# A two-layer transformer on one core: stage setups moved into the stages, feed-forward weights split during layer two's attention, four buffers of gathered expert rows

## The chip, the core and the metric

The kernel runs on one core of a Trainium2 chip. The metric is the device time of one execution, in microseconds (us). The engines are TensorE (PE in the rows, PEld for its weight loads), VectorE (DVE), ScalarE (ACT), GpSimd (POOL) and SyncE (SP), which here only issues transfers. Each engine runs its own list of instructions in order and waits on semaphores for the others.

## What is computed

Two layers over 16 x 256 tokens of width 256. Layer one is a cross-attention with 16 heads and a mixture of 16 experts, of which each token takes four. Layer two is a cross-attention over the batch and a gated feed-forward network.

```python
x = x + L0_xattn(layernorm(x), ctx, ctx, mask, Wq, bq, Wk, bk, Wv, bv, Wo, bo)
x = x + L0_ffn(layernorm(x), router_w, router_b, gate_up, gate_up_bias, down, down_bias)
x = x + L1_xattn(layernorm(x), ctx, ctx, Wq, bq, Wk, bk, Wv, bv, Wo, bo)
x = x + L1_ffn(layernorm(x), w_gate, w_up, w_down)

# L0_ffn: four experts of 16 per token
topv, topi = top_k(logits, 4); topw = softmax(topv)
gate = minimum(gu[..., ::2], 7.0); up = clip(gu[..., 1::2], -7.0, 7.0)
act = (up + 1.0) * gate * sigmoid(gate * 1.702)
out = einsum('te,teh->th', scores, act @ down + down_bias)

# L1_ffn: h = silu(x @ wg.T) * (x @ wu.T); out = h @ wd.T, integer weights scaled by 1/127
```

## The kernel before

The kernel is four stages, each a block (or two) in which every engine has its list; a block ends in a barrier of all engines. Products are taken in float16 parts: a weight or an activation is split into a high part (ACT) and a low part, the rest (DVE), and three products replace one.

**Attention** (`attention`, used twice). A setup block (line 201) loads the four weight matrices and splits them, loads biases, masks (layer one only) and constant key and query rows, works out `bo + bv @ Wo`, and, with masks, a flag that says whether any entry is masked. In layer two it also loads the tables `slots` and `weights` (lines 217, 218) that say which four expert rows belong to a token and with which weights: 16 loads of 512 pieces of 16 bytes each. Behind its barrier follows the main block (line 367). It works on 16 units of 256 tokens in a software pipeline: iteration u runs from -5 on, and in it the 16 heads k = 0 to 15 are passed through. In iteration u, POOL converts the context of unit u+4 (lines 447, 449) and, in layer two, gathers the expert rows of unit u+5 (line 457: eight indirect transfers); DVE adds those rows to x (`add_expert`) and takes the statistics of unit u+4, POOL and ACT normalize it (lines 463 to 471, 571); PE projects Q, K and V of unit u+3 (line 790), takes the scores of unit u+2 (line 872) and the transposed scores, exponentials and values of unit u, and DVE takes row maxima (line 715). The second half of the heads of unit u-1 is turned at k=4; DVE inverts the sums at k=5 (`invert`, line 600) and multiplies at k=6 (`weigh`, line 605), behind that head's row maxima; PE turns the product at k=7 (line 909).

In layer one the same loop also routes: it picks four experts for each token, writes the token's number to its place in the table `row_tokens` (POOL, line 428), and stores normalized rows in `moe_rows`. Between the iterations it splits the weights of experts 0 to 7, one at the end of each of the iterations -5 to 2 (`EXPERT_AT`, `expert_high`, `expert_low`); ACT issues the loads (two raw buffers, line 1643), of experts 0 and 1 before the loop.

**Experts** (`routed_experts`). After a short block of counting, 80 tiles of 256 slots. SP loads a tile's list of tokens (line 1113), eight tiles ahead; POOL copies it (line 1157) and gathers the rows (line 1162, two transfers) three tiles ahead into two buffers; PE transposes them (line 1281), takes gate and up products (1296) and, two steps later, the down product (1311). Experts 8 to 15 are split in the first 16 steps, loaded by ACT from the block's start on. SP stores the weights table at step 0 (line 1127) and the slots table at step 9 (line 1134), each as 4096 pieces of 16 bytes.

**Feed-forward** (`gated_ffn`). A setup block (line 1362) loads the integer weights, splits them in six parts (ACT lines 1386 and 1382, DVE 1404), works out whether any low part is nonzero, and loads the first two x units; then eight units of 512 tokens, which begin with the statistics of x (line 1550).

What sets the order is the code: each engine's list is written in the order of these loops, and there is no scheduler.

## Time and profile before

| | |
|---|---|
| median of 3 runs | 1565.19 us (1552.47 to 1570.16) |
| the profiled execution | 1560.43 us, of which the span of the trace is 1558.5 |
| PE / DVE / ACT / POOL busy | 74% / 60% / 48% / 53% |
| mean granted clock | 0.909 |
| layer one's attention, experts, layer two's attention, feed-forward | about 0 to 503, 503 to 975, 975 to 1377, 1377 to 1558 |

Times in the rows are microseconds from the start of the span. A row of the timeline has its start, its duration, the engine, the line of the code, the operation, what is written from what is read, and in brackets how long the engine had been idle before it and whose end or transfer released it. SPq, ACTq and POOLq rows are issues of transfers.

### The profile page before, as it was taken

The page shows a single profiled execution, that of the slowest core. Times are in us where ns is not written, and L with a number is a line of the kernel's source. Part 1 is how long each engine was busy: PE and PEld are TensorE (multiplying, and loading weights), DVE is VectorE, ACT ScalarE, POOL GpSimd, SP SyncE. Part 2 cuts the span into 40 slices and gives each one's busy share as a digit, 9 for nine tenths or more (in the row PEclk, how much of TensorE's full clock was granted, in tenths as well). Part 3 has the DMA queues.
Part 4 walks back from the last instruction along what each step waited for, and adds up shares of the span by engine and source line. Part 5 has one row for each costly group of instructions (what it writes and reads, how often), then busy time and mean ns, then how long its engine had stood idle before and what let it go on. Part 6 is the DMA issues. An engine that isn't in the chain of part 4 may idle for free. (4 is left out here: it accounts for less than half of the span.)

```text
span 1558.5 us, 35113 instructions
## 1 busy us (share of the span) xinstructions
PE 1159.3 (74%) x11011; PEld 865.5 (56%) x11012; DVE 936.0 (60%) x2206; ACT 746.1 (48%) x1455; POOL 821.9 (53%) x984
## 2 busy tenths in 40 slices
PE   0678889999860376799999997026788878818997
PEld 0356666666540265688887886014566666614555
DVE  3687778888630374566665664136787777435662
ACT  2256666776640154455555553013555555634442
POOL 4222447666575464567776773477676662004442
PEclk9899999999975698999999999567999999959999
DMA  5443243332110547233333343534454442131321
GB/s 157 109 109 83 76 76 80 87 83 55 44 29 9 74 139 137 78 107 105 107 106 106 103 106 84 104 107 136 131 148 138 135 129 72 33 103 55 109 78 55
DMA packets 146544, 147.39 MB, mean 95 GB/s; under 512 B 47912, under 2 KB 122200, under 8 KB 146392
## 3 DMA queue, kind: packets, MB, share of 16 engines
q1 hardware_dynamic: 119792, 95.31, 21.5%
q0 software_dynamic: 17920, 37.84, 9.9%
q10 hardware_dynamic: 8704, 12.58, 2.7%
q8 instruction: 73, 1.20, 0.4%
q14 instruction: 55, 0.45, 0.1%
HBM read 81.69 MB, written 38.27 MB: 77 GB/s over the span
## 5 line engine op out<-in xcount | busy, mean ns | idle before, releaser
L493 ACT ACTIVATE l_pt<-l_ps_t 128x512 f32<-128x512 f32 (+1 forms) x512 | 243.4, 492 | 233.2 <-PE l_ps_t L840 226.7
L715 DVE TENSOR_REDUCE l_mx<-l_ps_s 128x2 f32<-128x512 f32 (+1 forms) x512 | 275.1, 548 | 118.5 <-PE l_ps_s L872 113.7
L1296 PE MATMUL cp_ps_g<-cp_xt,ro_wexp 128*128 128x256 f16 x1920 | 227.3, 276 | 26.3 <-ACT cp_xt L1242 10.3
L1162 POOL DMA_INDIRECT cp_rows<-moe_rows,cp_now x160 | 173.4, 1084 | 95.5 <-POOL cp_now L1157 64.4
L1296 PEld LDWEIGHTS cp_ps_g<-cp_xt,ro_wexp 128*128 x1920 | 183.5, 99 | 57.9 <-issue 34.1
L457 POOL DMA_INDIRECT l_picked<-expert_rows,l_slots x128 | 137.2, 1072 | 56.0 <-issue 36.4
L1214 DVE TENSOR_SCALAR cp_gate<-cp_ps_g,ex_g_bias 128x256 f32<-128x256 f32 x160 | 70.0, 479 | 152.1 <-PE cp_ps_g L1296 152.1
L428 POOL DMA_INDIRECT row_tokens<-l_token_id,ro_pos x128 | 125.8, 982 | 43.8 <-issue 43.6
L1167 POOL TENSOR_TENSOR cp_a_lo<-cp_act_f,cp_a_hi 128x512 f16<-128x512 f32 x80 | 95.5, 1194 | 62.9 <-ACT cp_a_hi L1251 62.1
L872 PE MATMUL l_ps_s<-ro_wexp 96*128 96x256 f16 x512 | 102.2, 283 | 18.5 <-issue 6.9
L1311 PE MATMUL cp_ps_y<-ro_wexp,cp_a_hi 128*128 x640 | 114.9, 274 | 0.0
L1251 ACT CAST cp_a_hi<-cp_act_f 128x512 f16<-128x512 f32 x80 | 49.4, 618 | 128.9 <-DVE cp_act_f L1223 128.9
L840 PE MATMUL l_ps_t<-ro_wexp 100*128 100x256 f16 x512 | 99.6, 277 | 5.6 <-ACT l_pt L493 5.1
L471 POOL TENSOR_TENSOR l_xin<-l_xin,l_bo 128x512 f32<-128x512 f32 x32 | 40.6, 1268 | 117.0 <-ACT l_xn L571 111.9
L872 PE MATMUL l_ps_s<-l_ks,l_qs 104*128 104x128 f16 x512 | 73.2, 230 | 38.6 <-issue 23.4
L1485 POOL TENSOR_TENSOR ff_hlo<-ff_hf,ff_hhi 128x512 f16<-128x512 f32 x48 | 56.1, 1176 | 81.3 <-ACT ff_hhi L1514 81.3
L1242 ACT COPY cp_xt<-cp_ps_x 128x1024 f16<-128x1024 f16 x80 | 80.2, 1004 | 34.6 <-PE cp_ps_x L1281 33.5
L1311 PE MATMUL cp_ps_y<-ro_wexp,cp_a_lo 128*128 x320 | 87.2, 273 | 0.0
L1247 ACT ACTIVATE cp_sg<-cp_gate 128x512 f32<-128x512 f32 x80 | 50.4, 630 | 73.1 <-DVE cp_gate L1214 73.1
L1281 PE MATMUL cp_ps_x<-ex_ident,cp_rows 128*128 128x128 f16 x640 | 50.0, 223 | 40.7 <-DMA cp_rows<-moe_rows,cp_now 40.4
L840 PE MATMUL l_ps_t<-l_qs,l_ks 108*128 108x128 f16 x512 | 69.6, 224 | 3.0 <-ACT l_pt L493 1.4
L1216 DVE TENSOR_SCALAR cp_up<-cp_ps_g,ex_g_bias 128x256 f32<-128x256 f32 x160 | 69.3, 475 | 0.0
(246 smaller groups left out, 2810.3 us busy)
## 6 DMA issues: line engine op xcount, KB each, us to landing
expert_rows<-cp_yout SPq DMA_DIRECT2D x80, 256.0 KB
l_cin<-in_ctxT SPq DMA_DIRECT2D x32, 256.0 KB
ro_raw<-in_gate_up ACTq DMA_DIRECT2D x16, 512.0 KB, 3.9
x<-l_yout SPq DMA_DIRECT2D x64, 128.0 KB
ro_wexp<-l_nat SPq DMA_DIRECT2D x48, 128.0 KB
ro_wexp<-l_nat SPq DMA_DIRECT2D x96, 64.0 KB
l_qs<-l_nat SPq DMA_DIRECT2D x48, 128.0 KB
l_ks<-l_nat SPq DMA_DIRECT2D x96, 64.0 KB
```

The lines of the kernel that those rows point to most:

```text
L428: nc.gpsimd.indirect_dma_start(route.table, bass.IndirectOffsetOnAxis(ap=route.pos[:, t, k:k + 1], axis=0), token_id[:, t:t + 1], None).th ...
L457: nc.gpsimd.indirect_dma_start(picked[:, n % 2, q, k], None, y_rows, bass.IndirectOffsetOnAxis(ap=slots[:, n * QT + q, k:k + 1], axis=0)). ...
L493: nc.scalar.activation(pt[:, h % 8], ps_t[:, at % 2, :, 0:span], ACT.Exp).then_inc(exp_done, 1)
L715: nc.vector.reduce_max(mx[:, n % 2, :, 8 * (k % 2) + k // 2], ps_s[:, at % 2, :, 0:span], AX_X).then_inc(max_done, 1)
L840: last = nc.tensor.matmul(ps_t[:, at % 2, kt, 0:span], ks[0:rows_t, u % KQ, key_head, kt * P:kt * P + P], qs[0:rows_t, u % KQ, h // 2, see ...
L872: last = nc.tensor.matmul(ps_s[:, at % 2, q, 0:span], qs[0:rows_s, n % KQ, h // 2, q * P:q * P + P], ks[0:rows_s, n % KQ, key_head, seen], ...
L1162: nc.gpsimd.indirect_dma_start(rows[:, n, h], None, route.rows_dram[:, :], bass.IndirectOffsetOnAxis(ap=now[:, n, h:h + 1], axis=0)).then_ ...
L1167: nc.gpsimd.tensor_tensor(a_lo[:, b], act_f[:, b], a_hi[:, b], ALU.subtract).then_inc(alo_done, 1)
L1214: nc.vector.tensor_scalar(gate[:, b, m], ps_g[:, b, m], g_bias[:, bass.ds(e, 1), m], LIMIT * WS, ALU.add, ALU.min).then_inc(gate_done, 1)
L1242: nc.scalar.copy(xt[:, 1 - b], ps_x[:, 1 - b]).then_inc(xt_copied, 1)
L1296: last = nc.tensor.matmul(ps_g[:, b, m], route.wexp[:, bass.ds(e, 1), cols:cols + P].rearrange("p o n -> p (o n)"), xt[:, b, part, c], sta ...
L1311: last = nc.tensor.matmul(ps_y[:, b, h], a[:, b, c, h * P:h * P + P], route.wexp[:, bass.ds(e, 1), cols:cols + D].rearrange("p o n -> p (o ...
```

## The change

1. The setup blocks of both attentions and of the feed-forward stage are gone. Their instructions stand in the main blocks, and whoever needs a result waits for its semaphore. DVE's part became `setup`, `mask_bias` and `mask_flag`, POOL's `constants`, `gather` and `first_norm`. PE runs the iterations -5 to -3 before it works out the mask flag and branches on it.
2. Experts 0 to 7 are split in the iterations -3 to 1, up to two per iteration. The loads of experts 0 and 1 are issued at the end of iteration -4; those of experts 8 and 9 in iteration 3.
3. Expert tiles: four buffers of gathered rows, gathered five tiles ahead; the loop is unrolled by four. The first two token lists have a semaphore of their own. A late expert is loaded in three parts over two steps. The tables are stored as 128 rows of 512 bytes, and at steps 10 to 17 sixteen DRAM-to-DRAM transfers of 512 pieces of 16 bytes write them in the order in which layer two wants them; there they are loaded with one transfer each.
4. The class `FeedForward` holds the last stage's weights. SP loads them in iterations 2 and 3 of layer two's attention, ACT and DVE split them at the end of iterations 5 to 12.
5. `weigh(u - 1, 1)` follows `invert` at k=5. In layer two's iterations before -2, `add_expert` runs at k=12 to 15 and the statistics at k=15.

```diff
-        EXPERT_AT = {u: u + 5 for u in range(-5, EARLY - 5)} if routing else {}
+        EXPERTS_AT = {-3: (0,), -2: (1, 2), -1: (3, 4), 0: (5, 6), 1: (7,)} if routing else {}
...
+                if adding:
+                    sp.dma_start(slots[:].rearrange("p t k -> p (t k)"), slots_view).then_inc(tables_loaded, 16)
+                    sp.dma_start(wts[:].rearrange("p t k -> p (t k)"), weights_view).then_inc(tables_loaded, 16)
+                load_x(sp, 0)
...
+                    if feed is not None and u in (2, 3):
+                        for n in range(3):
+                            feed.load(sp, 3 * (u - 2) + n)
...
+                    if u > -5:
+                        if u > -4:
+                            gather(u + 5)
+                        first_norm(u + 4)
+                        if u == -4:
+                            gather(u + 5)
+                            if routing:
+                                constants()
+                    else:
+                        gather(u + 5)
+                        if not routing:
+                            constants()
...
+                        if routing and u == -4 and k == 15:
+                            act.wait_ge(w_low, 4)
+                            act.wait_ge(flagged, 2)
+                            for e in range(2):
+                                route.load_expert(act, e, e_loaded[e])
...
+                    for e in EXPERTS_AT.get(u, ()):
+                        expert_high(e)
+                    if feed is not None:
+                        if 0 <= u - 5 < FEED_PARTS:
+                            feed.split_high(act, u - 5)
+                        if 0 <= u - 7 < FEED_PARTS:
+                            feed.sum_low(act, u - 7)
...
+                nc.vector.memset(ks[0:96, 0:2], 0.0).then_inc(ks_set[0], 1)
+                if not routing:
+                    nc.vector.memset(ks[0:96, 2:4], 0.0).then_inc(ks_set[1], 1)
...
                         if k == 5 and live(u - 1):
                             invert(u - 1, 1)
-                        if k == 6 and live(u - 1):
                             weigh(u - 1, 1)
...
+                    if u == -5:
+                        if not adding:
+                            statistics(0)
+                        setup()
+                        if masks:
+                            mask_bias()
+                    if u == -3 and masks:
+                        mask_flag()
...
+                    for u in ITERATIONS[0:3]:
+                        step(u)
+                    pe.wait_ge(flagged, 4)
+                    nc.tensor.matmul(ps_a[0:1, 0, 0:1], lowest[:], ones[:], start=True, stop=True).then_inc(counted, 1)
+                    pe.wait_ge(flagged, 6)
+                    run_by_flag(nc, pe, any_masked[:], lambda: run_units(lambda u: step(u, masks=None), -2), lambda: run_units(step, -2))
...
-                            sp.dma_start(weights_dram.rearrange("(t p) k -> p t k", p=P), wts[:]).then_inc(tables_stored, 16)
+                            sp.dma_start(weights_dram[:, :], wts[:].rearrange("p t k -> p (t k)")).then_inc(tables_stored, 16)
...
+                        if isinstance(i, int) and 10 <= i < 18:
+                            if i == 10:
+                                sp.wait_ge(tables_stored, 32)
+                            n = i - 10
+                            sp.dma_start(next_slots[16 * n:16 * n + 16, :].rearrange("b (h g k) -> b h g k", h=2, k=K), by_unit(slots_dram)(n)).then_inc(tables_moved, 16)
+                            sp.dma_start(next_weights[16 * n:16 * n + 16, :].rearrange("b (h g k) -> b h g k", h=2, k=K), by_unit(weights_dram)(n)).then_inc(tables_moved, 16)
...
                     for j in range(IDX):
-                        load_tokens(j, first_loaded)
+                        load_tokens(j, first_loaded if j < 2 else second_loaded)
...
+                        if live(i, 5):
+                            n = (b4 + 1) % 4
+                            n2 = n % 2
+                            if isinstance(i, int) and i + 5 < IDX:
+                                pool.wait_ge(first_loaded, 32)
+                                if i + 5 >= 2:
+                                    pool.wait_ge(second_loaded, 16 * (IDX - 2))
...
                 for b in range(2):
+                    sp.dma_start(xin[:, b], x_in(b)).then_inc(x_loaded[b], 16)
                     sp.sem_inc(stored[b], 16)
```

At three places the order of the instructions is shown; a row has the line, the operation and its tiles. First DVE at the start of layer one, before; `ro_wexp` is an expert's split weights, `l_stats` and `l_mv` the statistics of a unit's x, `l_xlo` and `l_nat` the low parts of x and of its projections.

```order
L201 UNCONDITIONAL_BRANCH
L590 UNCONDITIONAL_BRANCH
L689 SCALAR_TENSOR_TENSOR ro_wexp<-ro_raw,ro_wexp 128x1024
L689 SCALAR_TENSOR_TENSOR ro_wexp<-ro_raw,ro_wexp 128x512
L696 BN_STATS l_stats<-l_xin 128x6 x2
L701 BN_AGGR l_mv<-l_stats 128x2 x2
L689 SCALAR_TENSOR_TENSOR ro_wexp<-ro_raw,ro_wexp 128x1024
L689 SCALAR_TENSOR_TENSOR ro_wexp<-ro_raw,ro_wexp 128x512
L737 TENSOR_TENSOR l_xlo<-l_ps_b,l_xhi 128x512
L614 SCALAR_TENSOR_TENSOR l_nat<-l_ps_b,l_bq,l_nat 128x256 x2
```

And now, from the bias sum on:

```order
L596 SCALAR_TENSOR_TENSOR l_bo<-l_ps_b,l_bo 128x256
L600 MEMSET l_ones 128x1
L601 TENSOR_SCALAR l_mbias<-ro_raw 128x1024
L603 TENSOR_REDUCE l_lowest<-l_mbias 128x1
L605 TENSOR_SCALAR l_lowest<-l_lowest 128x1
L757 TENSOR_TENSOR l_xlo<-l_ps_b,l_xhi 128x512
L631 SCALAR_TENSOR_TENSOR l_nat<-l_ps_b,l_bq,l_nat 128x256 x2
L716 BN_STATS l_stats<-l_xin 128x6 x2
L721 BN_AGGR l_mv<-l_stats 128x2 x2
L631 SCALAR_TENSOR_TENSOR l_nat<-l_ps_b,l_bk,l_nat 128x256 x2
L709 SCALAR_TENSOR_TENSOR ro_wexp<-ro_raw,ro_wexp 128x1024
L709 SCALAR_TENSOR_TENSOR ro_wexp<-ro_raw,ro_wexp 128x512
```

No expert stands ahead of the first projection's low part (L757, before L737) any more, and the first unit's statistics come earlier in the list, before the weights' split.

Next POOL at the start of layer two's attention, before; `l_picked` are gathered expert rows, `l_chi` and `l_clo` the parts of the context.

```order
L253 MEMSET l_ks 128x8192
L254 MEMSET l_v 128x4096
L201 UNCONDITIONAL_BRANCH
L420 UNCONDITIONAL_BRANCH
L457 DMA l_picked<-expert_rows,l_slots 128x256 x8
L447 CAST l_chi<-l_cin 128x512
L449 TENSOR_TENSOR l_clo<-l_cin,l_chi 128x512
L457 DMA l_picked<-expert_rows,l_slots 128x256 x8
L463 TENSOR_SCALAR l_rstd<-l_mv 128x2
```

And now:

```order
L360 AFFINE_SELECT l_ident<-l_ident 128x128 x2
L384 DMA l_picked<-expert_rows,l_slots 128x256 x8
L366 MEMSET l_v 128x4096
L427 CAST l_chi<-l_cin 128x512
L429 TENSOR_TENSOR l_clo<-l_cin,l_chi 128x512
L391 TENSOR_SCALAR l_rstd<-l_mv 128x2
L392 TENSOR_SCALAR l_shift<-l_mv 128x2
L394 TENSOR_TENSOR l_rstd<-l_rstd,l_half 128x2
L397 TENSOR_TENSOR l_shift<-l_shift,l_rstd 128x2
L400 TENSOR_TENSOR l_xin<-l_xin,l_bo 128x512
L384 DMA l_picked<-expert_rows,l_slots 128x256 x8
L427 CAST l_chi<-l_cin 128x512
```

The first unit's gathers stand ahead of the memset of `l_v`, the keys' memset has gone to DVE, and the first unit's normalization stands ahead of the second unit's gathers.

Last DVE inside a unit of layer one, before; `l_mx` are row maxima, `l_rec` the inverted sums, `l_an` the weighed heads.

```order
L657 TENSOR_TENSOR l_hot<-l_where,l_iota 128x128
L600 RECIPROCAL l_rec<-l_ps_a 128x16
L715 TENSOR_REDUCE l_mx<-l_ps_s 128x2
L664 TENSOR_REDUCE ro_took<-l_hot 128x32
L605 TENSOR_TENSOR l_an<-l_ps_a,l_rec 128x2x128
L614 SCALAR_TENSOR_TENSOR l_nat<-l_ps_b,l_bq,l_nat 128x256 x2
```

And now:

```order
L667 MAX ro_best<-l_logits 128x8 x2
L735 TENSOR_REDUCE l_mx<-l_ps_s 128x2
L672 MAX_INDEX l_where<-ro_best,l_logits 128x8 x2
L735 TENSOR_REDUCE l_mx<-l_ps_s 128x2
L677 TENSOR_TENSOR l_hot<-l_where,l_iota 128x128
L617 RECIPROCAL l_rec<-l_ps_a 128x16
L622 TENSOR_TENSOR l_an<-l_ps_a,l_rec 128x2x128
```

The weighing stands directly behind the reciprocal; a row maximum that waits for TensorE and a routing sum no longer stand between them.

## Rows read from the trace of the kernel before

**Rows 1.** Two stretches: length, busy us of PE, PEld, DVE, ACT, POOL (x instructions).
```profile
508.00:536.00 28.00, 5.74 (x44) 4.66 (x45) 5.21 (x11) 3.21 (x3) 11.06 (x12) 0.53 0.65 88
975.00:1033.00 58.00, 2.55 (x10) 1.44 (x10) 12.08 (x22) 4.19 (x7) 32.17 (x32) 0.50 0.45 100
```

**Rows 2.** Timeline, layer one's start: start us, us, engine line op out<-in xcount [idle before <-releaser].
```profile
12.71 0.40 DVE L273 CAST l_yout<-l_bvc 128x256 f16<-128x256 f32 x1 [1.63 <-DMA ro_raw<-in_maskT]
...
17.98 0.17 DVE L277 TENSOR_SCALAR l_bq<-l_bq 128x2 f32<-128x2 f32 x1 [4.40 <-DMA ro_wexp<-in_key_rows]
...
20.73 0.40 DVE L291 SCALAR_TENSOR_TENSOR l_bo<-l_ps_b,l_bo 128x256 f32<-128x256 f32 x1
...
28.37 1.06 ACT L519 ACTIVATE ro_wexp<-ro_raw 128x1024 f16<-128x1024 f32 x1 [18.01 <-DMA ro_raw<-in_down]
...
40.66 0.40 PE L790 MATMUL l_ps_b<-l_xhi,l_wq 128*128 128x256 f16 x1 [4.03 <-DVE l_xlo L737]
...
52.68 0.60 ACT L576 ACTIVATE l_v<-l_ps_b 128x512 f32<-128x512 f32 x1 [2.77 <-PE l_ps_b L790]
...
54.77 1.83 DVE L689 SCALAR_TENSOR_TENSOR ro_wexp<-ro_raw,ro_wexp 128x1024 f16<-128x1024 f32 x2 [4.93 <-ACT ro_wexp L520]
```

**Rows 3.** Timeline, start of the expert tiles.
```profile
509.52 7.25 SPq L1113 DMA_DIRECT2D cp_row_token<-row_tokens  x9
...
517.16 0.18 POOL L1157 COPY cp_now<-cp_row_token 128x2 int32<-128x2 int32 x1 [5.22 <-DMA cp_row_token<-row_tokens]
...
518.15 0.57 SPq L1127 DMA_DIRECT2D weights<-ex_wts  x1
...
529.78 1.89 PE L1281 MATMUL cp_ps_x<-ex_ident,cp_rows 128*128 128x128 f16 x16 [22.02 <-DMA cp_rows<-moe_rows,cp_now]
```

**Rows 4.** DMA issues: out<-in engine op xcount, KB each, median us to landing.
```profile
l_slots<-slots SPq DMA_DIRECT2D x8, 8.0 KB, 2.5
...
weights<-ex_wts SPq DMA_DIRECT2D x1, 64.0 KB, 11.4
...
ff_xin<-x SPq DMA_DIRECT2D x8, 512.0 KB, 4.5
```

**Rows 5.** Timeline, TensorE behind the slots store.
```profile
612.21 1.03 PE L1281 MATMUL cp_ps_x<-ex_ident,cp_rows 128*128 128x128 f16 x8 [8.28 <-DMA cp_rows<-moe_rows,cp_now]
```

**Rows 6.** Timeline, start of layer two's attention.
```profile
976.04 3.47 DVE L268 MEMSET l_ks<- 128x4096 uint32 x1 [12.39 <-PEq L1107]
...
1003.88 0.17 DVE L277 TENSOR_SCALAR l_bq<-l_bq 128x2 f32<-128x2 f32 x1 [16.29 <-DMA l_qs<-in_query_rows]
...
1005.98 0.97 POOL L457 DMA_INDIRECT l_picked<-expert_rows,l_slots  x1 [19.45 <-DVEq L365]
...
1032.07 0.61 POOL L447 CAST l_chi<-l_cin 128x512 f16<-128x512 f32 x1
```

**Rows 7.** Timeline, start of the feed-forward stage.
```profile
1378.53 0.43 SPq L1370 DMA_DIRECT2D ff_xin<-x  x1
...
1380.90 0.84 ACT L1386 ACTIVATE ff_wg<-ff_wint 128x768 f16<-128x768 int32 x1 [11.54 <-DMA ff_wint<-in_wg]
...
1396.17 1.41 DVE L1550 BATCH_NORM_STATS2 ff_stats<-ff_xin 128x6 f32<-128x256 f32 x4 [0.86 <-PEq L1362]
```

**Rows 8.** Timeline, ACT after an expert's split in layer one.
```profile
115.10 0.60 ACT L493 ACTIVATE l_pt<-l_ps_t 128x512 f32<-128x512 f32 x1 [2.03 <-PE l_ps_t L840]
```

**Rows 9.** Waits in 700 to 940: engine tile line <- releaser: total us, times, longest.
```profile
PEld cp_ps_x L1281 <- DMA cp_rows<-moe_rows,cp_now: 4.3, 4, 1.5
```

**Rows 10.** Timeline, ACT at a unit's end in layer two.
```profile
1197.93 0.38 ACT L493 ACTIVATE l_pt<-l_ps_t 128x256 f32<-128x256 f32 x1 [1.64 <-PE l_ps_t L840]
```

**Rows 11.** Timeline, TensorE behind the weighing of heads.
```profile
311.52 0.66 PE L909 MATMUL l_ps_a<-l_ident,l_an 128*128 128x128 f32 x4 [0.95 <-DVE l_an L605]
...
312.46 0.27 PE L790 MATMUL l_ps_b<-l_chi,l_wk 128*128 128x256 f16 x1
```

**Rows 12.** Line 605, the weighing: who waited for it (us, times).
```profile
  PE l_ps_a L909: 28.7, 28
```

520 lines of the change are left out of this document (267 added, 253 removed).

## The prediction

> **What bounds the kernel now.** I read the profile in this order: the busy table by stretch, then the timeline at the start of every stage, then the waits of the expert stage. No single engine bounds the kernel. TensorE is close to its limit only inside the stages. At their starts it is nearly idle: 5.7 of 28 us busy as the expert tiles begin, 2.6 of 58 us as layer two's attention begins [rows 1]. Since every stage is a block of its own that ends in a barrier, whatever the first product of a stage waits for adds directly to the time. So the forecast is a sum over five places: four starts, and one wait inside the units.
>
> At the start of layer one the first projection runs at 40.66 [rows 2]. Until then the setup waits 4.40 for key rows, and ACT waits until 28.37 for expert 0, whose loads are issued behind the barrier, which nobody passes before the bias sum ends at 21.13 (20.73 + 0.40). At the expert tiles the first gather needs the list of its tokens, which POOL copies only at 517.16 after a wait of 5.22, because it waits for all eight lists. The rows it gathers then land at 529.78, behind a store of 4096 pieces of 16 bytes issued at 518.15 [rows 3], which itself takes 11.4 [rows 4]. A second such store, of the slots, is followed by a stop of 8.28 for rows [rows 5]. In layer two the setup waits for the slot and weight tables and then for key rows until 1003.88; the first gather runs at 1005.98 [rows 6]. In the feed-forward stage x is asked for at 1378.53, but its statistics run at 1396.17, behind the split of the weights [rows 7].
>
> **A. Layer one's start: 16 us less.** What is removed: the barrier, the wait for key rows (now waited for by the first scores only), and the splits of experts 0 and 1 ahead of the first projection. What stays, in order: the last weight part is ready at 11.1 (12.71 less its wait of 1.63). The bias product and the mask bias follow: the constant chain took 8.4 from 12.71 to 21.13, of which 4.0 remain without the wait [rows 2]. I take 3.8, since the mask's reduction now comes behind. So ACT may ask for experts at 14.9. Four issues of the 0.57 that SP's issue takes [rows 3] are 2.3, two conversions before the projection some 1.2 (an estimate: two casts like the 0.40 of 12.71, of twice the elements each, less their fixed part), and the projection runs at 18.4 instead of 40.66: 22.2 gained.
>
> Two things are given back. The flag that says whether any mask is set is now worked out behind V of the first unit and expert 0's split. Before, V's copy ran at 52.68 and the split of the running expert ended at 56.60. The flag's product, two small operations and the register read come on top: about 2.0, an estimate; the old chain with its mask work took 2.75 [rows 2]. And experts 1 to 6 are split two to an iteration. One expert between two iterations left TensorE waiting: ACT's next exponential stood 2.03 for it [rows 8]. Three iterations get one more and one later iteration gets none: two extra experts net, at 1.83 (DVE's split) to 2.03 each, so 4.0 at most. 22.2 - 2.0 - 4.0 = 16.2. POOL's constants, moved behind the first normalization, cost nothing: they are needed by V of unit 0, some 12 us after the projection, and the two large memsets take 3.5 each, as DVE's of that size does [rows 6]. Were they exposed, 7. The key-row and x loads that changed place on SP are not needed before the first scores. Bounds: 12 to 20.
>
> **B. Expert tiles: 21 us less.** Only two lists are waited for. The loads are issued 0.8 apart (nine in 7.25), the first at 509.52, so the eighth near 515.1 and the second near 510.3. POOL copied 2.1 after the eighth; 2.1 after the second is 512.4 instead of 517.16. The weights store is now 128 pieces of 512 bytes; nothing stands in front of the rows. Four gathers, each about 1.3 with its pause, and the two copies before them end near 519 and land near 520, and the first transposes run there instead of at 529.78 [rows 3]: 10 less. The slots store becomes 128 pieces too: the stop of 8.28 goes. In the steady part gathers two steps earlier remove the waits for rows: 4.3 on four occasions in 240 us [rows 9], about 4 in all. On the other side stand sixteen new moves between steps 10 and 17, DRAM to DRAM, together 8192 pieces of 16 bytes. The rows bound them: a store of 4096 pieces takes 11.4 to land, so 8192 hold the queues 23 in sum; a load of 512 pieces takes 2.5, hardly more than any small load [rows 4]. They are spread over eight steps, with rows gathered five tiles ahead. I take 1.5 exposed; bounds 0 and 23. Fetching an expert in three pieces over two steps adds one issue of about 0.5 on ACT per expert, hidden in ACT's idle time; exposed, 3. 10 + 8.3 + 4 - 1.5 = 20.8. Bounds: 0 to 27.
>
> The Trainium skill (DMA: Bandwidth & Descriptors, Specifications) says that transfers below 512 bytes do not reach line rate and turn into read-modify-write. That the 16-byte store takes 11.4 for 64 KB agrees with it. It speaks against the moves, whose share is the first rival.
>
> **C. Layer two's start: 23 us less.** Now the tables are two loads of 128 pieces, issued first. They should land near 978.4 (an estimate: DVE begins at 976.04, SP a little earlier; two issues, and 2.5 to land). From the first gather (1005.98) to the copy of unit 1's context (1032.07) POOL needed 26.1: sixteen gathers, unit 0's context copies and its normalization [rows 6]. The order changes, the work does not, but two things come between: the memset of v (3.5, as DVE's) and a wait of about 0.8 (an estimate), since the normalization now stands ahead of the second unit's gathers and has to wait for DVE's additions. 978.4 + 26.1 + 3.5 + 0.8 = 1008.8 instead of 1032.07: 23.3 less. The first projection gains about ten more, because the norm of unit 0 now goes ahead of the gathers of unit 1; but the fill is POOL's chain, with the same work per unit before and after, so what counts is the 23.3. Bounds: 17 and 33.
>
> **D. Feed-forward start: 13 us less.** x is asked for first, 0.9 sooner, and takes 4.5 to land [rows 4], so the statistics run near 1382.2 instead of 1396.17 [rows 7]: 14.0 less. The split moves into layer two's units 5 to 12: twelve operations on ACT, each about the 0.84 of the row at 1380.90, and six on DVE of about that length, at the end of an iteration. There ACT idles 1.64 before the next unit's first scores, whose data are not there [rows 10]; so I take 1.0 exposed in all. Uncovered it is 10 to 11. SP issues six loads of 384 KB in units 2 and 3, far ahead of their use. Bounds: 3 to 15.
>
> **E. The weighing moved up: 3 us less.** DVE now weighs the second half of the heads right behind the reciprocal. TensorE waited for that operation 28.7 us in 28 units, 0.95 in the unit shown, before the product at 311.52 [rows 11, 12]. What comes after gains less. The K projection at 312.46 waits for DVE's low part of Q, which runs only after ACT has written the high part, at the same time as now. I take 0.1 per unit. Bounds: 0 and 28.7.
>
> **Sum.** 16.2 + 20.8 + 23.3 + 13.0 + 3.0 = 76.3. The profiled execution took 1560.4, so 1484. The median of the runs is 4.8 higher than that execution; I take 1485.
>
> **Rivals.** *Given back by the moves*: the 8192 small pieces hold gathers or late experts by their whole 23 instead of 1.5. For it: both 16-byte stores did hold gathers. Against it: rows are five tiles ahead. Time: 1485 + 21 = 1506. *Weighing frees the whole stall*: 28.7 rather than 3: 1459. Against it: K's own wait. *DVE's memsets hold POOL's gathers in layer two*: DVE zeroes both halves of the keys, two memsets of the 3.47 seen at 976.04 [rows 6], so until about 983, while POOL issues gathers. The trace of before has no gather beside a memset. If they hold POOL fully, the first gather starts at 983 and not 978.4, and 4.6 are lost: 1490. The Trainium skill (SBUF — State Buffer, SBUF: two separate sides) states such a lock on a port that DVE and GpSimd share; no run so far shows it here. *Slower than before*: the table moves become the bound. For that the pieces would have to cost 76 + 16 more than taken, so 92 + 1.5 over 8192, 11.4 ns each against the 2.8 the row gives (11.4 us over 4096); from that price on the kernel takes over 1576. *No effect*: the waits behind the barriers come back as semaphore waits at the same places: 1560. Against it: the waits read above are for transfers that now start earlier or are smaller.
>
> **Chances.** The forecast, 1472 to 1497: 0.62. Given back: 0.15. Weighing: 0.07. Memsets: 0.11. Slower: 0.02. No effect: 0.03. The range goes from 1458 to 1511: it takes in the moves and the weighing, and leaves out the last two and the tails. The measurement cannot tell less than about 1% from no change, which is 1549.5 here: faster 0.95, within 1% 0.03, slower 0.02.
>
> **What the profile after would show.** A: the first projection near 18, the first reduction of scores near 40. B: the first gate product about 14 after the token lists are first asked for, no stop of several us for rows near step 9, and none at steps 10 to 18. C: the copy of unit 1's context some 34 after the block starts, and the first gather within 4. D: statistics some 5 after the stage starts. E: no wait for the weighing, and hardly a shorter unit. I am wrong if TensorE shows a new wait on rows during the moves, if the layer-two units become longer by more than 0.2 while the weights are split, or if a start is shorter but the stage ends no earlier.

## The result and the profile after

The changed kernel takes 1482.63 us (median of 4 runs, 1475.79 to 1487.86), the kernel before 1562.78 (median of 4, 1552.47 to 1570.16): a ratio of 0.949, 95% interval 0.942 to 0.956. The profiled execution of the changed kernel took 1475.79, with a span of 1473.9; before it was 1558.5, so 84.6 of the span are gone. The forecast was 1485.

The gain by stage, each counted from the stage's own first event in the trace to the next stage's:

| | predicted | measured |
|---|---|---|
| layer one's attention (A, half of E) | 17.7 | 21.1 |
| expert tiles (B) | 20.8 | 35.8 |
| layer two's attention (C, half of E, the split of D) | 23.8 | 13.0 |
| feed-forward stage (D) | 14.0 | 14.7 |

The sum (84.6 against 76.3) came out within 10 us because two errors of opposite sign nearly cancel: the expert tiles gained 15 more than forecast, layer two's attention 11 less. That the total is so close is in part luck. Every total also carries TensorE's granted clock, which falls for single units here and there: the same fifteen units of layer one took 315 to 339 us in the profiles of the changed kernel and of its eleven variants below, and those of layer two 254 to 262 in the eight profiles that leave that stage's units alone. So what follows compares stages, places and units, and totals only where they were timed several times.

The stage starts, with columns as in [rows 1]: length, then busy us of PE, PEld, DVE, ACT and POOL. The two stretches begin at the same events as those of [rows 1].

```profile
487.00:515.00 28.00, 13.33 (x97) 10.52 (x98) 12.47 (x22) 7.38 (x9) 19.77 (x22) 0.63 0.23 60
918.00:976.00 58.00, 8.74 (x49) 5.57 (x50) 21.70 (x40) 7.45 (x14) 38.70 (x44) 0.59 0.58 141
```

TensorE does 13.33 where it did 5.74, and 8.74 where it did 2.55. Rows picked out of the timeline at the same places, columns as in [rows 2]:

```profile
14.01 0.69 DVE L601 TENSOR_SCALAR l_mbias<-ro_raw 128x1024 bf16<-128x1024 int32 x1
18.25 0.40 PE L832 MATMUL l_ps_b<-l_xhi,l_wq 128*128 128x256 f16 x1 [3.00 <-DVE l_xlo L757]
36.00 0.69 DVE L735 TENSOR_REDUCE l_mx<-l_ps_s 128x2 f32<-128x512 f32 x1 [1.58 <-PE l_ps_s L917]
...
491.08 0.19 POOL L1224 COPY cp_now<-cp_row_token 128x2 int32<-128x2 int32 x1 [0.27 <-DMA cp_row_token<-row_tokens]
496.44 1.04 PE L1356 MATMUL cp_ps_x<-ex_ident,cp_rows 128*128 128x128 f16 x8 [9.82 <-DMA cp_rows<-moe_rows,cp_now]
...
918.23 0.33 SPq L270 DMA_DIRECT2D l_slots<-next_slots  x1
921.27 0.97 POOL L384 DMA_INDIRECT l_picked<-expert_rows,l_slots  x1 [1.40 <-DMA l_wts<-next_weights]
924.54 3.47 DVE L584 MEMSET l_ks<- 96x4096 uint32 x1 [0.80 <-issue]
926.31 3.67 POOL L384 DMA_INDIRECT l_picked<-expert_rows,l_slots  x1 [0.30 <-issue]
928.48 0.67 DVE L589 SCALAR_TENSOR_TENSOR l_wk<-l_w_raw,l_wk 128x512 f16<-128x512 f32 x1
941.95 3.25 DVE L643 SCALAR_TENSOR_TENSOR l_xin<-l_picked,l_wts,l_xin 128x256 f32<-128x256 f32 x8 [8.05 <-DMA l_picked<-expert_rows,l_slots]
946.37 0.24 POOL L391 TENSOR_SCALAR l_rstd<-l_mv 128x2 f32<-128x2 f32 x1 [7.12 <-DVE l_mv L721]
960.44 0.62 POOL L427 CAST l_chi<-l_cin 128x512 f16<-128x512 f32 x1
...
1311.53 1.40 DVE L1624 BATCH_NORM_STATS2 ff_stats<-ff_xin 128x6 f32<-128x256 f32 x4 [2.22 <-DMA ff_xin<-x]
```

In layer one the first projection comes at 18.25, not 40.66 [rows 2], and the first score maximum at 36.00. In the kernel before that maximum is this row:

```profile
56.51 1.28 DVE L715 TENSOR_REDUCE l_mx<-l_ps_s 128x2 f32<-128x512 f32 x2
```

In the expert tiles the first rows are transposed 9.82 after TensorE ran dry, not 22.02 [rows 3]. In layer two the first gather comes 3.0 after the first load, but DVE then stands 8.05 for gathered rows, POOL 7.12 for DVE's statistics, and the second unit's context is copied 42.2 after that load: 56.9 before [rows 6], 14.7 gained where 23.3 were forecast. The feed-forward statistics run 8.5 after layer two's last output, where it was 23.2, and now wait for x itself.

One more view, 300 us of steady expert tiles in the kernel before (length, busy us of PE and the other engines, and in the last three columns granted clock, DMA share and GB/s):

```profile
660.00:960.00 300.00, 289.32 (x2766) 244.57 (x2764) 182.95 (x360) 159.35 (x242) 203.23 (x234) 1.00 0.35 104
```

and in the changed kernel, PE alone:

```profile
605.00:905.00 300.00, 298.44 (x2938) 1.00 0.38 108
```

TensorE's idle time falls from 10.7 to 1.6 us, at a granted clock of 1.00 in both (the higher of its two levels, 2.4 GHz). A tile takes 4.70 on average instead of 4.99 (between the copies of y of tiles 16 and 76: 282.0 against 299.4). That is 17.4, where I had put 4.

### The profile page after: what moved, and what is told of

Read it like the earlier page. It is cut to its first block and busy times, and to the rows that moved or that the text cites. A ratio compares the mean times of both kernels' runs of the same rounds, so it can differ in the third digit from the quotient of the medians.

```text
span 1473.9 us, 34906 instructions
## 1 busy us (share of the span) xinstructions
PE 1153.6 (78%) x11011; PEld 871.1 (59%) x11012; DVE 972.4 (66%) x2207; ACT 741.7 (50%) x1455; POOL 825.2 (56%) x983
## 3 DMA queue, kind: packets, MB, share of 16 engines
q0 software_dynamic: 17920, 37.84, 11.1%
## 5 line engine op out<-in xcount | busy, mean ns | idle before, releaser
L1229 POOL DMA_INDIRECT cp_rows<-moe_rows,cp_now x160 | 163.9, 1025 | 93.9 <-POOL cp_now L1224 66.1
L384 POOL DMA_INDIRECT l_picked<-expert_rows,l_slots x128 | 142.0, 1110 | 38.6 <-issue 37.2
L408 POOL DMA_INDIRECT row_tokens<-l_token_id,ro_pos x128 | 125.8, 983 | 42.4 <-issue 42.3
L1234 POOL TENSOR_TENSOR cp_a_lo<-cp_act_f,cp_a_hi 128x512 f16<-128x512 f32 x80 | 95.8, 1197 | 35.8 <-ACT cp_a_hi L1320 34.6
L1291 DVE SCALAR_TENSOR_TENSOR cp_up<-cp_up,cp_gate 128x512 f32<-128x512 f32 x80 | 83.8, 1048 | 2.8
L832 PE MATMUL l_ps_b<-l_chi,l_wk 128*128 128x256 f16 x256 | 56.5, 288 | 23.2 <-DVE l_nat L631 23.2
L917 PEld LDWEIGHTS l_ps_s<-ro_wexp 96*128 96x128 f16 x512 | 46.7, 102 | 45.1 <-issue 21.5
```

Of the source, the lines that this page charges most:

```text
L384: nc.gpsimd.indirect_dma_start(picked[:, n % 2, q, k], None, y_rows, bass.IndirectOffsetOnAxis(ap=slots[:, n * QT + q, k:k + 1], axis=0)). ...
L408: nc.gpsimd.indirect_dma_start(route.table, bass.IndirectOffsetOnAxis(ap=route.pos[:, t, k:k + 1], axis=0), token_id[:, t:t + 1], None).th ...
L917: last = nc.tensor.matmul(ps_s[:, at % 2, q, 0:span], qs[0:rows_s, n % KQ, h // 2, q * P:q * P + P], ks[0:rows_s, n % KQ, key_head, seen], ...
L1229: nc.gpsimd.indirect_dma_start(rows[:, n, h], None, route.rows_dram[:, :], bass.IndirectOffsetOnAxis(ap=now[:, n, h:h + 1], axis=0)).then_ ...
L1234: nc.gpsimd.tensor_tensor(a_lo[:, b], act_f[:, b], a_hi[:, b], ALU.subtract).then_inc(alo_done, 1)
L1291: nc.vector.scalar_tensor_tensor(up[:, b], up[:, b], (1 + LIMIT) * WS, gate[:, b], ALU.min, ALU.mult).then_inc(upg_done, 1)
```

## Experiments

The pace below is the mean time of a tile between the copies of y of tiles 16 and 76. The first four kernels had one execution each, beside one of the kernel before on the same chip (1570.88).

**Where do the expert tiles gain 17.4 instead of 4?** The kernel before, with a loop of four tiles per turn instead of two:

```diff
-                with eng.Fori(HEAD // 2, TILES // 2 - 1 - IDX // 2) as r:
-                    for b in range(2):
+                with eng.Fori(HEAD // 4, (TILES - 4 - IDX) // 4) as r:
+                    for b in range(4):
```

> The kernel before, with one thing from the change: the loop over expert tiles holds four tiles per turn instead of two. Two row buffers and gathers three tiles ahead stay. In the trace of before the outputs of tiles 16 to 76 are 4.99 us apart (660.52 to 959.94), after the change 4.70. Theory 1 (fewer turns of the loop: in before TensorE sat idle for 'issue' some 15 us in 300): the pace falls to 4.8 or less, the time to about 1550 (10 to 15 less than before). Theory 2 (the two extra tiles of lead for the gathers): the pace stays at 4.95 to 5.0 and the time within 4 us of before.

Measured: 1580.20, and a pace of 4.96 against 4.99. The loop's turns are not the cause.

The changed kernel, gathering three tiles ahead as before, still into four buffers:

```diff
-                        if live(i, 5):
-                            n = (b4 + 1) % 4
+                        if live(i, 3):
+                            n = (b4 + 3) % 4
...
-                            pool.wait_ge(xt_done, at(i + 1))
+                            pool.wait_ge(xt_done, at(i - 1))
```

> The changed kernel with its four row buffers and its loop of four, but the rows are gathered three tiles ahead as before, not five. Theory 2 (lead): the pace of tiles 16 to 76 goes from 4.70 back to 4.9 to 5.0, and the time up by 12 to 18 us, to about 1490 to 1500. Theory 1 (turns of the loop): pace 4.6 to 4.75, time within 5 us of the changed kernel.

Measured: 1515.88, a pace of 5.06, and an expert stage 30 longer. Its waits in 650 to 950 show what came back:

```profile
PE cp_ps_x L1356 <- DMA cp_rows<-moe_rows,cp_now: 7.5, 11, 1.7
PE cp_ps_g L1371 <- issue: 5.2, 17, 0.5
```

In the changed kernel the first row is absent and the second is 0.7 on 3 occasions (605 to 905). The lead of five tiles is the whole gain of the steady part: of the 30 us, 17.6 were lost in tiles 24 to 76. Another 15.1 went in tiles 9 to 24, beside the table moves (below), and the first tiles came 2.7 sooner. Whether the lead also covers those moves is not shown, since a kernel with the lead of five lost 12 there too.

**What do the table moves cost?** The changed kernel with each move made twice, the second time into a spare table:

```diff
+                            sp.dma_start(spare_slots[16 * n:16 * n + 16, :].rearrange("b (h g k) -> b h g k", h=2, k=K), by_unit(slots_dram)(n)).then_inc(tables_moved, 16)
...
+                            sp.dma_start(spare_weights[16 * n:16 * n + 16, :].rearrange("b (h g k) -> b h g k", h=2, k=K), by_unit(weights_dram)(n)).then_inc(tables_moved, 16)
```

> The changed kernel, with each of the sixteen table moves issued a second time, to spare tables that nobody reads: 16384 pieces of 16 bytes instead of 8192, in steps 10 to 17. The prediction (hidden, about 1.5 us exposed): the time from tile 9's output to tile 15's, 38.2 us in the changed kernel, grows by 1 to 3. Rival (they hold the gathers by their whole time): it grows by 15 to 23, and TensorE shows waits for gathered rows.

Measured: 1556.49. Tiles 9 to 15 took 66.6 instead of 38.2: 28.4 more, above both expectations. The loss goes on behind them: tiles 15 to 19 took 44.0 instead of 18.5, and the whole expert stage 57 more. SP's issues and ACT's copy of y, from the timeline, and below them the waits of 596 to 672:

```profile
639.76 5.98 SPq L1200 DMA_DIRECT2D next_weights<-weights  x1
645.78 6.74 SPq L1201 DMA_DIRECT2D spare_weights<-weights  x1
653.04 0.37 SPq L1171 DMA_DIRECT2D cp_row_token<-row_tokens  x1
654.45 0.60 ACT L1329 ACTIVATE cp_yout<-cp_ps_y 128x512 f32<-128x512 f32 x1 [10.12 <-DMA expert_rows<-cp_yout]
```
```profile
ACT cp_yout L1329 <- DMA expert_rows<-cp_yout: 31.4, 5, 10.6
PE cp_ps_g L1375 <- DVE ro_wexp L1285: 18.6, 1, 18.6
POOL cp_now L1228 <- DMA cp_row_token<-row_tokens: 18.5, 3, 8.2
```

A move's issue takes 0.55 as a rule, but 2.9 to 6.7 in twelve of the 32, and SP stands in it. Behind SP wait the token lists and the stores of y. The stores of tiles 10 to 16 were issued 9.4 to 14.1 after their copies, where 0.09 is usual, and landed another 10.5 to 16.3 after that, where some 2 is usual in steady tiles. So the cost is not that of held gathers, which I had weighed; TensorE shows no wait for gathered rows there. What stops is SP's list, and the stores behind the moves also land late.

With single moves the profiled run of the changed kernel shows no loss at this place (tiles 15 to 19 took 18.5, as steady tiles do). Other kernels with the same moves did not always fare so well: they took 23.9 to 30.3 in four of them. In the longest of these, the run with the weighing back at k=6, ACT's copy of tile 16 waits for the store of tile 14. That store was issued 0.76 after its copy and landed some 18.3 later, while a token list took 6.99 to issue:

```profile
625.24 0.36 SPq L1189 DMA_DIRECT2D expert_rows<-cp_yout  x1
627.44 6.99 SPq L1170 DMA_DIRECT2D cp_row_token<-row_tokens  x1
643.59 0.60 ACT L1326 ACTIVATE cp_yout<-cp_ps_y 128x512 f32<-128x512 f32 x1 [9.81 <-DMA expert_rows<-cp_yout]
```

**Why does layer two's start gain only 14.7?** The changed kernel, with key and query rows and all later loads of x and context held back until the first unit's rows have been gathered:

```diff
+                if adding:
+                    load_x(sp, 1)
+                    sp.wait_ge(picked_up[0], 16 * QT * K)
```

> The changed kernel; in layer two SP issues the key and query rows, and all x and context loads after the second unit's x, only when the first unit's eight gathers have landed. In the changed kernel the additions of the first unit begin 23.7 us after SP's first issue (918.23 to 941.95), 8 us behind the last gather's issue. Theory (these loads hold the gathers on the transfer engines): the additions begin 5 to 7 us earlier, the fifth gather's issue of 3.67 us falls to about 1, and the stage gets 5 to 8 us shorter. Rival (DVE's memset holds POOL, the port lock of the prediction): the long issue stays at 3.7 and the landing comes at most 2 us earlier.

Measured: 1489.04. The second context copy came at 37.5 after the first load instead of 42.2, and DVE's additions waited 2.52 instead of 8.05:

```profile
957.66 2.46 DVE L647 SCALAR_TENSOR_TENSOR l_xin<-l_picked,l_wts,l_xin 128x256 f32<-128x256 f32 x4 [2.52 <-DMA l_picked<-expert_rows,l_slots]
```

So 4.7 of the missing 8.6 are loads that stand in the gathers' way in this profile. In the two versions at the end, which hold the same loads back, the copy comes at 38.9 and 38.6, 3.3 and 3.6 earlier. Seven profiles without the edit, DVE's memsets as they were, have it at 42.0 to 43.0. Which loads are they? The same wait, placed behind the key and query rows and the second unit's x, so that only later x and context loads are held:

```diff
                     sp.dma_start(qs[96:rows_s].rearrange("p b h t -> p (b h t)"), query_rows).then_inc(rows_loaded, 16)
                 load_x(sp, 1)
+                if adding:
+                    sp.wait_ge(picked_up[0], 16 * QT * K)
```

> The changed kernel, in which only the later x and context loads of layer two (units two to four of x) wait for the first unit's gathered rows; key and query rows are loaded where they were. Theory (the big x loads, 256 KB each, fill the queues in which the gathers stand): the copy of the second unit's context comes 37.5 to 39 us after layer two's first load, as with everything held back (37.5), instead of 42.2. Rival (the key and query rows hold the gathers): it stays at 41 to 42.2. Total within 10 us of the changed kernel either way.

Measured: ratio 0.947 (0.944 to 0.951); the copy at 41.2. The theory falls: holding the big x loads alone brings 1.0 of the 4.7. Key rows ahead of the gathers account for the rest, or key rows and x loads together; x loads allowed and key rows held was not tried.

The fifth gather's issue takes 3.67 in the changed kernel. Does DVE's second memset do that? It was moved behind the setup:

```diff
                 nc.vector.memset(ks[0:96, 0:2], 0.0).then_inc(ks_set[0], 1)
-                if not routing:
-                    nc.vector.memset(ks[0:96, 2:4], 0.0).then_inc(ks_set[1], 1)
...
+                        if not routing:
+                            nc.vector.memset(ks[0:96, 2:4], 0.0).then_inc(ks_set[1], 1)
```

> The changed kernel, in which DVE writes the second half of layer two's key zeros only behind its setup work, so no DVE memset lies beside the fifth gather issue. Theory (that issue is long, 3.67 us instead of 0.95, because its queue is full of x loads): it stays at 3 or more, and the copy of the second unit's context stays at 42 after the first load. Rival (a lock between DVE's memset and POOL): it falls to 1 to 1.3, and the copy comes at about 39.5. Total within 6 us of the changed kernel in both.

Measured: ratio 0.951 (0.945 to 0.957); the copy at 42.4. The rival was right on the issue and wrong on the time. The fifth gather takes 0.95, the fourth 1.32. The memset is not all that holds it, though: in the changed kernel the long gather ends 2.0 after the memset, and 0.8 after the second of DVE's weight splits (L589, the row at 928.48). In all eleven profiles with that memset in place it ends 0.8 after the first, second, third or fourth of these splits, which follow one another every 0.6. Here the splits come later, and the fourth gather ends 0.8 after the first of them. So splits hold a gather too, and this run does not part them from the memset. Moreover, POOL's memset of v now holds a DVE conversion that took 0.29 in the changed kernel, and the moved memset stands ahead of the additions:

```profile
939.22 0.69 DVE L587 SCALAR_TENSOR_TENSOR l_wq<-l_w_raw,l_wq 128x512 f16<-128x512 f32 x1 [1.26 <-ACT l_wq L574]
941.04 0.95 POOL L384 DMA_INDIRECT l_picked<-expert_rows,l_slots  x1 [0.30 <-issue]
945.74 3.52 POOL L366 MEMSET l_v<- 128x4096 f32 x1
946.41 3.01 DVE L589 CAST l_yout<-l_bvc 128x256 f16<-128x256 f32 x1 [2.74 <-DMA l_bo<-in_L_bo]
953.07 3.47 DVE L808 MEMSET l_ks<- 96x4096 uint32 x1 [0.80 <-issue]
956.46 3.12 DVE L641 SCALAR_TENSOR_TENSOR l_xin<-l_picked,l_wts,l_xin 128x256 f32<-128x256 f32 x8
```

The additions begin 24.0 after the first load (23.7 in the changed kernel). DVE and POOL hold each other; moving one of them changes which one waits.

**Does the earlier weighing bring 3?** The changed kernel with the weighing back at k=6:

```diff
                             invert(u - 1, 1)
+                        if k == 6 and live(u - 1):
                             weigh(u - 1, 1)
```

> The changed kernel with the weighing of the second half of the heads back behind the next head's row maxima (k=6), as before the change. Theory (the wait for the weighing is mostly covered by the wait of the next projection for Q's low part): 0.1 us longer in each of 32 units, 3 in all. Rival (the whole stall of TensorE comes back): 0.8 to 0.95 a unit, 26 to 29 in all, so about 1510.

Measured: ratio 0.945 (0.939 to 0.950), not slower than the changed kernel's 0.949. The units tell it, taken between two outputs at a granted clock of 1.00: length, PE busy, clock, DMA share, GB/s, first a unit of layer one, then one of layer two. With the weighing at k=6, in the kernel before and in this one:

```profile
297.22:319.37 22.15, 20.83 (x214) 1.00 0.31 85
1117.54:1135.83 18.29, 15.18 (x196) 1.00 0.50 146
```
```profile
286.44:308.59 22.15, 20.83 (x214) 1.00 0.35 86
1163.14:1181.45 18.31, 15.19 (x196) 1.00 0.51 139
```

and at k=5, in the changed kernel:

```profile
277.97:299.99 22.02, 20.82 (x213) 1.00 0.34 85
1143.30:1161.80 18.50, 15.19 (x196) 1.00 0.53 140
```

In layer one the edit gains 0.13 a unit, about the 0.1 I took. In layer two it loses 0.2. Over some twelve full units each, 1.6 gained and 2.4 lost nearly cancel: E is worth nothing. Neither theory nor rival had a loss, and why layer two loses was not found.

**What do two experts per iteration cost?** One per iteration instead, from -3 to 4:

```diff
-        EXPERTS_AT = {-3: (0,), -2: (1, 2), -1: (3, 4), 0: (5, 6), 1: (7,)} if routing else {}
+        EXPERTS_AT = {u: (u + 3,) for u in range(-3, EARLY - 3)} if routing else {}
```

> The changed kernel, in which the experts of layer one's attention are split one per iteration, from the iteration -3 to 4, instead of up to two per iteration from -3 to 1; the loads of experts 8 and 9 move from iteration 3 to 6. Theory (each extra expert in the pipeline's fill costs 1.8 to 2.2): the first unit's output comes 8 to 9 earlier (three doubled iterations, each with two more long operations on ACT and DVE, lie ahead of it), and most of this is lost again in the units 1 to 3, which then have an expert each: net 2 to 4 faster at the stage's end. Rival (the splits lie in idle time): the first unit's output moves by under 2, and so does the end.

Measured: ratio 0.951 (0.947 to 0.954). From the first projection to the first output it took 91.1 instead of 99.4: 8.3 earlier, as expected. Most of this was lost again in the next three units, which take 75.4 instead of the changed kernel's 68.1. From the first projection to the end of these units it took 166.5, and 167.5 to 171.0 in the eleven kernels with the doubled order. That leaves 1.0 to 4.5, near the theory's 2 to 4. But the kernel is not faster: behind those units TensorE's granted clock stays low for three more.

```profile
142.11:168.39 26.28, 22.66 (x214) 0.94 0.40 99
168.39:193.05 24.66, 21.04 (x213) 1.00 0.36 73
193.05:225.67 32.62, 26.19 (x214) 0.84 0.41 86
225.67:249.14 23.47, 22.13 (x212) 0.94 0.48 104
249.14:279.74 30.60, 24.03 (x216) 0.89 0.48 96
```

Experts are split in the first three of these five. The kernel before shows the same in its unit with expert 7 (27.66 us at 0.88), while the changed kernel's unit with expert 7 takes 23.3 at 1.00. Whether the lower clock comes from the gaps that the splits leave isn't settled by these runs, since single units at 0.84 to 0.95 stand in every profile.

**Are layer two's units longer through the feed-forward split?** The split four iterations later, half of it in the drain:

```diff
-                        if 0 <= u - 5 < FEED_PARTS:
-                            feed.split_high(act, u - 5)
+                        if 0 <= u - 9 < FEED_PARTS:
+                            feed.split_high(act, u - 9)
```

> The changed kernel with the split of the feed-forward weights in iterations 9 to 16 instead of 5 to 12, so that half of it lies where the pipeline of layer two drains. Theory (split operations in the full units cost a little each): the fifteen units between layer two's first and last output take 3 less, about 255 us instead of 258. Rival (they are hidden; layer two's units are longer for another reason, the weighing): 258 stays. Feed-forward statistics 8.5 behind the last output in both.

Measured: ratio 0.951 (0.945 to 0.957). The fifteen units took 260.1, not 255, but that sum moves by more than 3 with the granted clock alone. Units at a granted clock of 1.00 stay at 18.5, and two of the drain (the last units, when no new one enters the pipeline) became 12.7 and 11.1 instead of 10.5 and 10.0. The theory falls: in the full units the split is hidden, in the drain it is not.

**Why does the pace fall from 4.6 to 4.8 at tile 50?** From there on DVE's product of up and gate (L1291) takes 1.5 to 1.9 instead of 0.69. POOL's subtraction of the low part was moved ahead of its gathers:

```diff
                     def step(i, b4):
                         b = b4 % 2
+                        if live(i, 0):
+                            pool.wait_ge(ahi_done, at(i))
+                            pool.wait_ge(y_done, at(i - 2))
+                            nc.gpsimd.tensor_tensor(a_lo[:, b], act_f[:, b], a_hi[:, b], ALU.subtract).then_inc(alo_done, 1)
                         if live(i, 5):
```

> The changed kernel, in which POOL subtracts the low part of the activation before it gathers rows in each tile step, not behind. Theory (from tile 50 on POOL's subtraction and DVE's clipping of up fall at the same time and hold each other; moving one of them parts them): the pace stays at 4.6 us per tile to the end instead of 4.82, about 6 us less for the expert stage. Rival (the two engines drift into each other in any order): 4.8 or more over a stretch of tiles as well, and the stage changes by under 3.

Measured: ratio 0.951 (0.945 to 0.956). The busy time of that DVE line in stretches of 60 us (with its count, then granted clock, DMA share, GB/s), in the changed kernel:

```profile
725.00:785.00 60.00, 10.15 (x14) 1.00 0.35 112
785.00:845.00 60.00, 24.38 (x13) 1.00 0.36 109
```

and here:

```profile
725.00:785.00 60.00, 8.99 (x13) 1.00 0.37 115
785.00:845.00 60.00, 16.96 (x13) 1.00 0.36 108
845.00:905.00 60.00, 23.56 (x12) 1.00 0.39 106
```

The rival holds: the stretch of long operations comes in either order (4.59 a tile in tiles 24 to 44, 4.80 in 44 to 64). Why it begins at that tile stays open, and that POOL's subtraction is what lengthens them is not shown.

**A better version.** The runs also showed layer one's first projection at 26.2 to 26.8 in three of the ten kernels with the changed start, and at 17.3 to 18.3 in the others. The timeline of one of the three (single experts):

```profile
13.94 1.27 POOL L400 TENSOR_TENSOR l_xin<-l_xin,l_bo 128x512 f32<-128x512 f32 x1 [3.18 <-DVE l_bo L596]
14.01 9.05 DVE L601 TENSOR_SCALAR l_mbias<-ro_raw 128x1024 bf16<-128x1024 int32 x1 [0.21 <-issue]
15.15 3.51 POOL L365 MEMSET ro_wexp<- 96x4096 f32 x1
18.60 3.51 POOL L366 MEMSET l_v<- 128x4096 f32 x1
```

DVE's mask bias takes 9.05 instead of 0.69: it began 0.07 behind a POOL operation and got through only after both of POOL's memsets. In the changed kernel it began 0.2 ahead of POOL. So a first version puts together what the runs spoke for: key rows behind the gathers as above, the weighing back at k=6, POOL's constants behind the mask bias, and one move per step, the slots' moves in the last steps:

```diff
+                        pool.wait_ge(flagged, 4)
                         nc.gpsimd.memset(ks[0:96, 2:4].bitcast(F32), 0.0).then_inc(ks_set[1], 1)
...
+                        if k == 6 and live(u - 1):
                             weigh(u - 1, 1)
...
+                        if isinstance(i, int) and TILES - 4 - IDX <= i < TILES + 4 - IDX:
+                            n = i - (TILES - 4 - IDX)
+                            sp.dma_start(next_slots[16 * n:16 * n + 16, :].rearrange("b (h g k) -> b h g k", h=2, k=K), by_unit(slots_dram)(n)).then_inc(tables_moved, 16)
```

> The changed kernel with four edits: key rows and later x loads of layer two behind the first gather; the weighing of heads back at k=6; POOL's constants in layer one behind DVE's mask bias; one table move per step (weights at steps 10 to 17, slots at steps 68 to 75). Expected by the runs so far: layer two starts 4.7 earlier, its fifteen units take 249 instead of 258, layer one's first projection comes at 17 to 18.5 and never at 26, tiles 15 to 19 take 18.4 to 19.1 us. Sum about 15 less than the changed kernel: near 1468, ratio to the kernel before 0.935 to 0.942. Rival (one edit's gain is in another's shadow): 0.943 to 0.949.

Measured: ratio 0.948 (0.944 to 0.952), so by the total the rival holds. Tiles 15 to 19 took 18.5 and the first projection came at 18.4, but the last fifteen tiles took 4.77 each instead of 4.27, since half of the moves now stood there: 7.5 lost. ACT's copy of y waits for its store again, 11.3 in 840 to 945. Layer two's units took 255.9, not 249.

The last version puts one move into each of the steps 10 to 25, for which eight more steps are written out ahead of the loop, and puts the weighing back in layer two alone; key rows and constants are as in the first:

```diff
-    HEAD = 2 * LATE + 4
+    HEAD = 2 * LATE + 12
...
-                        if isinstance(i, int) and 10 <= i < 18:
+                        if isinstance(i, int) and 10 <= i < 26:
...
                             invert(u - 1, 1)
+                        if k == (5 if routing else 6) and live(u - 1):
                             weigh(u - 1, 1)
```

> The changed kernel with: key rows and later x loads of layer two behind the first gather; POOL's constants in layer one behind DVE's mask bias; the weighing back at k=6 in layer two alone; one table move per step, at steps 10 to 25, with eight more steps written out. Expected: layer two's second context copy at 37.5 to 39 (42.2 in the changed kernel); undisturbed units of layer two 18.3 instead of 18.5; first projection at 17 to 18.5; tiles 15 to 30 at 4.5 to 4.8 each with none above 5.5, and the last fifteen tiles at 4.1 to 4.3 as in the changed kernel (4.77 with moves among them). Against the changed kernel 4 + 2 and, on average over runs, some 2 for the constants and 4 for the moves: 8 to 13 less, a ratio to the kernel before of 0.940 to 0.944. Rival (moves on steps 18 to 25 cost 0.9 each as in the last tiles, and the clock takes back the rest): 0.946 to 0.951.

Measured: 1481.63, ratio 0.941 (0.938 to 0.944), in the range expected. Tiles 15 to 24 took 4.5 to 4.7 each, the last fifteen 4.28, the context copy came at 38.6, the first projection at 17.5, and units of layer two at a granted clock of 1.00 took 18.3. It is the lowest ratio of all kernels here, 0.8% below the changed kernel's 0.949. The two intervals (0.938 to 0.944 and 0.942 to 0.956) still overlap a little, and the two medians by themselves are 1 us apart, beside kernels before of 1573.24 and 1562.78. So that it beats the changed kernel is likely, not shown.

## Why the prediction was right

The method held: the gain is a sum over stage starts, and each start moved by what stood ahead of its first product. Two of its terms were mis-sized: the waits of the steady expert tiles (4 taken, 17.4 measured) and POOL's wait at layer two's start (0.8 taken, 7.12 measured). Their errors have opposite signs, so the near hit of the total is partly luck. The last step was also loose: the sum's 1484 and the 4.8 that the median lies higher make 1489, and 1485 was taken.

**A** (16.2). The first projection at 18.4 was forecast, 18.25 came. The first maximum was 20.5 earlier, against 22.2 - 2.0 = 20.2; "near 40" in the list of what would show was a slip, the sum says 36. The doubled experts cost what was forecast: the first output gained 8.8 less than the first maximum, and two units later the gain stands at 17.2. Of these, 5.5 came in one unit. In it the kernel before splits expert 7 at a granted clock of 0.88, and the changed kernel splits none at 1.00, so the clock has a share in it. The run with single experts puts their net price at 1.0 to 4.5, with 4.0 taken. "Cost nothing; were they exposed, 7" for POOL's constants was right in the profiled run by 0.2 us of luck; in three kernels they cost 8.5.

**B** (20.8, measured 35.8). The start (10.6 at the first gate product, 10 forecast) and the slots stop with the moves (tiles 9 to 15: 7.4 less, 8.3 - 1.5 = 6.8 forecast) fit. The failed term is "about 4 in all" for the steady part, which measured 17.4. I counted the one wait that names the rows [rows 9]. TensorE's idle time was 10.7 over the sixty tiles, of which only 5.1 name the rows. It fell to 1.6, which is 9.1 of the 17.4. The other 8.3 lie in TensorE's busy time (288.7 against 280.4); since the ends of matmuls are modelled, that can hide short waits. The bound that was missing is the pace of a tile with nothing to wait for: 4.59 in the changed kernel's tiles 24 to 44, where TensorE is busy throughout, against 4.97 in the same tiles before.

**The moves** (1.5 exposed). Right in the profiled run, wrong as a typical value: 0 to 12 from kernel to kernel. The rival named the price (tens of us) and the wrong place. It is SP's issues that stretch and the stores of y that land late, not the gathers. The Trainium skill (DMA: Bandwidth & Descriptors, Specifications) says that transfers below 512 bytes do not reach line rate; these pieces are of 16, and the 8 KB moves of the doubled kernel agree with it, which landed 11.7 to 16.4 after their issue (medians by table), where 512 KB loads of x take 4.5 [rows 4].

**C** (23.3, measured 14.7). The step that failed is "the order changes, the work does not", and in the sum the wait of about 0.8. POOL's work is the same, but POOL now waits 7.12 for DVE's statistics, because the additions wait for gathered rows. These rows move beside key rows, weights and x, all issued at once with no setup ahead of them. The runs that held key rows and x back gained 3.3 to 4.7 of the 8.6. The gather held beside the memset is some 2.7, by its issue time. On POOL's list the two make up the gap: 6.3 of wait beyond the 0.8, and 2.7 of gather. But the 2.7 did not come back when the memset moved, so what each cause is worth is not settled. Another 2.9 were lost in the units: 0.2 in each full unit comes with the weighing, and the rest is within what the granted clock moves.

**D** (14.0 at the start). There were 14.7 gained from the last output to the statistics, and the split is hidden in the full units: right.

**E** (3). Worth nothing: 0.13 gained in units of layer one, 0.2 lost in units of layer two.

The memsets' rival has its lock, and in one place that I had not weighed (layer one's mask bias) it costs more than in the place that I had. The trace of before already had a sign of such a lock: beside DVE's split of an expert, POOL's subtraction took 2.01 where it takes 1.15 alone.

```profile
37.45 2.01 POOL L449 TENSOR_TENSOR l_clo<-l_cin,l_chi 128x512 f16<-128x512 f32 x1
```

## What to carry to other kernels

When a setup moves into its stage, sum the stage starts, but then look at what runs at the same time for the first time: transfers issued together, and long DVE and POOL operations side by side. Size a removed wait by the pace of the same loop where nothing waits, not by the one row that names the wait. Spread small-piece transfers so thinly that the issuing engine never stands in one of them, and have that engine issue nothing urgent behind them.

## What the hardware showed that was not expected

DVE and POOL exclude each other on some operations, and the one that loses may wait for several of the winner's operations in a row: 9.05 us for a 0.69 us operation beside two memsets of 3.51. The Trainium skill (SBUF — State Buffer, SBUF: two separate sides) states the lock, for the whole of an instruction, to whichever starts first; the traces agree on who goes first (0.07 and 0.2 us decided it), but here the wait outlasted one instruction. POOL loses in the same way: its long gather outlasts DVE's memset and one to four of the weight splits behind it, and ends 0.8 after the last of these. And it isn't every pair: gathers beside the same kind of memset took 0.94 to 0.97 three times, before one took 3.67.

The issue of an 8 KB transfer in 512 pieces took 0.55 us or up to 6.74, and a token list behind such transfers up to 6.99. Stores of y, some 2 us from issue to landing in steady tiles, took 10.5 to 18.3 among them. Twice the number of such transfers turned a hidden cost into 57 us.
